# Second-pass scores one by one, weighting in two halves of queries, zero products in the last unit of an attention kernel

### What is the reference?

```python
def _L0_attn_ref(x, qkv_w, qkv_b, proj_w, proj_b):
    ...
    scores = jnp.einsum('bhqe,bhke->bhqk', q, k) * scale
    attn = jax.nn.softmax(scores, axis=-1)
    out = jnp.einsum('bhqk,bhke->bhqe', attn, v)
    ...
x = x + _L0_attn_ref(_layernorm(x, axis=-1), L0_attn_qkv_w, L0_attn_qkv_b, L0_attn_proj_w, L0_attn_proj_b)
```

### Which lines change?

Each second-pass score has its own wait for its bank and its own signal to ScalarE, so the signal counts steps instead of pairs. The weighting of a key tile is done in two halves of 256 queries, the first between scores 0 and 1 of the next tile, the second after score 3. In the last unit two zero products of 512 columns are issued in every tile but the first (`WARM` was 0 before).

```diff
@@ -39,7 +39,7 @@
 LEAD = 10
 HOLE = 1
 BURST = 16
-WARM = 0
+WARM = 1
 PART_RING = 4
 P_RING = 2
 
@@ -1076,7 +1076,7 @@
                 if u + 1 < UNITS:
                     load_maxima(sp, u + 1)
                 if u + CHUNKS < UNITS:
-                    sp.wait_ge(s2_ready, (u + 1) * SLOTS)
+                    sp.wait_ge(s2_ready, (u + 1) * STEPS)
                     load_q(sp, u + CHUNKS, q_loaded[u % CHUNKS])
                 if u % CHUNKS == CHUNKS - 1 and u // CHUNKS + 2 < GROUPS:
                     load_k(sp, u // CHUNKS + 2, slice(0, T), k_loaded[u // CHUNKS % 2])
@@ -1155,32 +1155,32 @@
                                             start=True, stop=True)
                 last.then_inc(s1_ready, 1)
 
-            def scores(u, n):
-
-
-                kt, p = n // 2, n % 2
-                if n == 0:
+            def scores(u, s):
+
+
+                kt, p, b = s // GH, s % GH // 2, s % 2
+                if s == 0:
                     pe.wait_ge(max_loaded, DMAS_M * (u + 1))
-                for b in range(2):
-                    s = 2 * n + b
-                    if u * STEPS + s >= len(S2B):
-                        pe.wait_ge(exped, u * STEPS + s - len(S2B) + 1)
-                for b in range(2):
-                    rows = slice(64 * b, 64 * b + ROWS_M)
-                    last = nc.tensor.matmul(m.ps[:, bank(u, 2 * n + b), :], k[u // CHUNKS % 2][rows, p, kt * P:(kt + 1) * P],
-                                            q[rows, u % CHUNKS, p, :], start=True, stop=True)
-                last.then_inc(s2_ready, 1)
-
-            def weigh(u, kt):
-
-                if kt == 0 and u >= 1:
+                if u * STEPS + s >= len(S2B):
+                    pe.wait_ge(exped, u * STEPS + s - len(S2B) + 1)
+                rows = slice(64 * b, 64 * b + ROWS_M)
+                nc.tensor.matmul(m.ps[:, bank(u, s), :], k[u // CHUNKS % 2][rows, p, kt * P:(kt + 1) * P],
+                                 q[rows, u % CHUNKS, p, :], start=True, stop=True).then_inc(s2_ready, 1)
+
+            def weigh(u, kt, part):
+
+
+                if part == 0 and kt == 0 and u >= 1:
                     pe.wait_ge(out_stored, u)
-                pe.wait_ge(exped, u * STEPS + (kt + 1) * GH)
+                if part == 0:
+                    pe.wait_ge(exped, u * STEPS + (kt + 1) * GH)
+                t = slice(part * CHUNK // 2, (part + 1) * CHUNK // 2)
                 for h in range(GH):
-                    last = nc.tensor.matmul(m.ps[32 * h:32 * h + VC, AVB, :], values[:, u // CHUNKS, kt, h, :],
-                                            ex[kt % P_RING][:, h, :], start=(kt == 0), stop=(kt == TILES - 1),
+                    last = nc.tensor.matmul(m.ps[32 * h:32 * h + VC, AVB, t], values[:, u // CHUNKS, kt, h, :],
+                                            ex[kt % P_RING][:, h, t], start=(kt == 0 and part == 0), stop=(kt == TILES - 1),
                                             skip_group_check=True)
-                last.then_inc(av_done, 1)
+                if part == 1:
+                    last.then_inc(av_done, 1)
 
             def ahead(u, n):
                 at = u + 1 + (n + LEAD) // SLOTS
@@ -1223,17 +1223,23 @@
             keep_warm(BURST)
             for u in range(UNITS):
                 for kt in range(TILES):
-                    scores(u, 2 * kt)
+                    at, tile = (u, kt - 1) if kt >= 1 else (u - 1, TILES - 1)
+                    scores(u, GH * kt)
+                    if at >= 0:
+                        weigh(at, tile, 0)
+                    scores(u, GH * kt + 1)
+                    scores(u, GH * kt + 2)
                     ahead(u, 2 * kt)
-                    if kt >= 1:
-                        weigh(u, kt - 1)
-                    elif u >= 1:
-                        weigh(u - 1, TILES - 1)
-                    scores(u, 2 * kt + 1)
+                    if u == UNITS - 1 and kt >= 1:
+                        keep_warm(WARM)
+                    scores(u, GH * kt + 3)
+                    if at >= 0:
+                        weigh(at, tile, 1)
                     ahead(u, 2 * kt + 1)
-                    if kt >= 1:
+                    if u == UNITS - 1 and kt >= 1:
                         keep_warm(WARM)
-            weigh(UNITS - 1, TILES - 1)
+            for n in range(2):
+                weigh(UNITS - 1, TILES - 1, n)
 
         @block.scalar
         def _(act):
@@ -1266,8 +1272,7 @@
                 for kt in range(TILES):
                     for h in range(GH):
                         s = kt * GH + h
-                        if h % 2 == 0:
-                            act.wait_ge(s2_ready, u * SLOTS + s // 2 + 1)
+                        act.wait_ge(s2_ready, u * STEPS + s + 1)
                         if h == 0 and u * TILES + kt >= P_RING:
                             act.wait_ge(av_done, u * TILES + (kt - P_RING + 1))
                         nc.scalar.activation(ex[kt % P_RING][:, h, :], m.ps[:, bank(u, s), :], ACT.Exp).then_inc(exped, 1)
```

### What does the profiler show before the change?

One profiled execution on the slowest core, in us unless ns is written; L12 is line 12 of the kernel. 1 busy time (PEld: TensorE's weight loads), 2 busy tenths in 40 slices (PEclk: granted clock), 3 DMA queues, 4 the chain that ended last, 5 costly groups with the idle time before them and its releaser, 6 DMA issues. The chain is left out here.

```text
span 1890.0 us, 22105 instructions
## 1 busy us (share of the span) xinstructions
PE 1536.2 (81%) x7342; PEld 738.4 (39%) x7342; DVE 1357.6 (72%) x1888; ACT 852.0 (45%) x1492; POOL 241.6 (13%) x146
## 2 busy tenths in 40 slices
PE   6986798888888888888888798899994356489999
PEld 3433333333333333333321443366662122256665
DVE  5776788888888888888830477656656999746554
ACT  2432217777777777777765244322223000042222
POOL 2223700000000000000000022211101324301110
PEclk8998669999999999999975899899996667799999
DMA  6000410001000100000000000000000000000000
GB/s 167 3 0 1 135 21 7 7 7 22 14 7 7 27 9 7 7 7 2 1 1 0 1 1 0 1 1 0 0 1 0 1 0 0 1 1 6 6 4 8
DMA packets 19971, 23.02 MB, mean 12 GB/s; under 512 B 2941, under 2 KB 13993, under 8 KB 19497
## 3 DMA queue, kind: packets, MB, share of 16 engines
q1 hardware_dynamic: 19880, 21.88, 4.7%
HBM read 16.36 MB, written 5.24 MB: 11 GB/s over the span
## 5 line engine op out<-in xcount | busy, mean ns | idle before, releaser
L1306 DVE TENSOR_REDUCE mx<-ps 128x2 f32<-128x1024 f32 x512 | 621.9, 1225 | 107.3 <-PE ps L1154 95.7
L1170 PE MATMUL ps<-q,k 35*128 35x512 f32 x1024 | 268.1, 513 | 140.1 <-ACT xn L1273 71.7
L1273 ACT ACTIVATE xT<-ps 128x512 f32<-128x512 f32 x512 | 277.9, 595 | 166.6 <-PE ps L1170 166.5
L1273 ACT ACTIVATE xn<-ps 128x512 f32<-128x512 f32 x512 | 278.2, 596 | 102.4 <-PE ps L1170 102.4
L1170 PEld LDWEIGHTS ps<-q,k 35*128 35x128 f32 x1024 | 106.7, 190 | 452.4 <-ACT xT L1273 223.7
L1154 PE MATMUL ps<-k,q 33*128 33x512 f32 x1024 | 225.8, 430 | 10.7 <-ACT outs L1264 8.4
L859 ACT ACTIVATE silu<-ps 128x512 f32<-128x512 f32 x144 | 85.3, 596 | 265.3 <-PE ps L832 261.9
L1154 PEld LDWEIGHTS ps<-k,q 33*128 33x128 f32 x1024 | 166.0, 308 | 28.8 <-DVE mx L1306 18.6
L894 DVE TENSOR_TENSOR hid<-ps,silu 128x512 f32<-128x512 f32 x144 | 97.8, 690 | 90.4 <-PE ps L836 88.7
L832 PE MATMUL ps<-xT,ew 128*128 (+1 forms) x288 | 150.4, 604 | 6.5 <-PEq L1664 4.8
L491 POOL TENSOR_TENSOR rstd<-var,neg_half 128x4 f32<-128x4 f32 x16 | 16.2, 1014 | 1073.6 <-DVE var L391 1073.6
(11 more groups left out here) (239 smaller groups left out, 1722.8 us busy)
## 6 DMA issues: line engine op xcount, KB each, us to landing
q<-q_halves SPq DMA_DIRECT2D x128, 32.0 KB
q<-neg_turned SPq DMA_DIRECT2D x256, 1.0 KB
k<-k_halves SPq DMA_DIRECT2D x24, 128.0 KB
ew<-in_L_ffn_w_dram SPq DMA_DIRECT2D x2, 1024.0 KB, 6.8
q_halves<-outs SPq DMA_DIRECT2D x4, 512.0 KB, 3.3
k_halves<-outs SPq DMA_DIRECT2D x4, 512.0 KB, 5.1
wraw<-in_L_ffn_w_dram SPq DMA_DIRECT2D x3, 512.0 KB, 5.4
k<-k_halves SPq DMA_DIRECT2D x16, 64.0 KB
```

The lines of the kernel that those rows point to most:

```text
L1170: last = nc.tensor.matmul(m.ps[:, bank(u, 2 * n + b), :], k[u // CHUNKS % 2][rows, p, kt * P:(kt + 1) * P], q[rows, u % CHUNKS, p, :], sta ...
L1273: nc.scalar.activation(ex[kt % P_RING][:, h, :], m.ps[:, bank(u, s), :], ACT.Exp).then_inc(exped, 1)
L1306: nc.vector.reduce_max(mx[:, 2 * p:2 * p + 2, qt, kc], m.ps[:, S1B[i % 2]:S1B[i % 2] + 2, :], AX.X)\
```

### How fast was the old version?

| | us |
|---|---|
| time, median of 3 runs (lowest to highest) | 1896.66 (1894.06 to 3246.35) |
| profiled execution, its time | 1891.69 |
| its span | 1890.0 |
| TensorE busy | 1536.2 (81%) |
| VectorE busy | 1357.6 (72%) |
| ScalarE busy | 852.0 (45%) |
| 500 to 860 us: TensorE, VectorE, ScalarE busy, of 360 us | 293.55, 305.99, 270.23 at clock 1.00 |
| 980 to 1000 us: TensorE, VectorE, ScalarE busy, of 20 us | 15.98, 0.00, 10.99 at clock 0.50 |

### What did the forecast say?

TensorE's issue order and the score–exponential loop were taken to set the pace, VectorE close behind. A 2.8 us tile instead of 2.92 gave -28 us, the last unit -2 us: 1867 us, range 1838 to 1915.

### What happened to the run time?

New time over old: 0.997, so close to no change.

The changed kernel takes 1889.57 us (median of 12 executions, 1887.0 to 1895.02), the kernel before 1895.25 us beside it. The ratio is 0.997, with a 95% interval of 0.9959 to 0.9982: faster by 0.3%, or about 6 us.

A forecast was written before the change was run, and what follows sets the result against it.

The forecast's parts named there:

- fill what the reordering frees: Last unit, clock already fallen: zero products fill TensorE time the reordering frees, so only -2 us is counted.
- they come too late to hold the clock: Last unit: the zero products start only after the clock has fallen; some 19 tiles run at half clock, 4.13 us each.
- The -20 us that the prediction named for a raised clock: Last unit: should the zero products raise the clock, 15 tiles give another -20 us.
- The steady tile: Steady stretch at full clock: a key tile goes from 2.92 us to 2.8 us, 0.12 us less.
- TensorE's own sum: Steady tile: 2 x 0.65 + 2 x 0.55 us, plus 0.1 to 0.2 for lost partners, 2.5 to 2.6 us.
- scores that lose their partner: Steady tile, TensorE: scores no longer issued in pairs add 0.1 to 0.2 us.
- The second fill of the half weightings: Steady tile, TensorE: each half weighting takes 0.55 us, half of 0.98 and some fill.
- The loop of the forecast: Steady tile: half weighting 0.55, score 1 to exponential 0.47, three exponentials 1.6, wake-up 0.15: 2.77 us.
- From tile to stretch: Steady stretch: 0.12 us less on some 237 tiles at full clock gives -28 us.
- The rival for a slower kernel: Steady tile: single scores run alone, TensorE needs 3.1 us, about 1940 us; slower by over 2% had chance 0.17.

### Why was the prediction wrong?

The forecast was 1867 us, some 30 us less: 28 us from the steady tiles and 2 us from the end of the attention. Measured were 1889.57 us, 5.7 us less than the 1895.25 us of the kernel before. By the traces, the stretch behind the first pass accounts for 13.6 us of the gap (11.6 us more instead of 2 us less) and the steady tiles for 11.3 us (16.7 us instead of 28 us).

**The step that failed: the zero products.** The prediction said that they "fill what the reordering frees", for -2 us in all behind the first pass. In truth that stretch grew from 85.1 to 96.7 us, and this is the main cause of the small result: with the zero products alone taken out, the changed kernel took 1868.35 us instead of 1889.57 us, 1.4% less than before the change. At half clock the new order left TensorE no gap that they could fill. They lengthened a tile from 3.82 to 5.20 us: 0.54 us each, and one of them stood between scores that otherwise run side by side, for another 0.3 us. Fifteen such tiles are 21 us. The prediction had priced a zero product by the idle time of the old order. That the kernel without zero products came within 2 us of the forecast is luck: its steady stretch gave 16.9 us and the stretch behind it 11.0 us, not 28 us and 2 us.

**That they come too late to hold the clock: right.** The clock fell between 954 and 956 us, about nine microseconds after the first pass had ended (945.3 us) and before the first zero product (963.9 us). With TensorE busy for 20.00 of 20 us it then stayed at 0.50. Begun where the first pass ends, two zero products a tile kept it at 1.00 to the end of the attention, and the kernel took 1852.31 us, 16.0 us less than with no zero products at all. The -20 us that the prediction named for a raised clock could nearly be had, by where they begin.

**The steady tile: right in size, and wrong, by little, in what bounds it.** Forecast were 2.8 us, from a loop of half weighting, score and three exponentials (2.77 us), with TensorE's own sum at 2.5 to 2.6 us. Measured are 2.78 us, but as TensorE's sum: it waits for nothing in the tile. The term that was too small is the 0.1 to 0.2 us for scores that lose their partner. It is 0.34 us: with scores kept side by side, the half weightings and single waits left as in the change, the tile took 2.44 us at full clock. The second fill of the half weightings was about right (2 x 0.55 us against 0.98 us).

The loop of the forecast is there all the same, and nearly as long. Just behind the first pass, while the clock is still full, the changed kernel runs the same order without first-pass pairs, and there the loop does set the pace. Two first half weightings and the exponentials between them:

```profile
949.04 0.62 PE L1179 MATMUL ps<-xT,values 128*9 128x256 f32 x8 [0.46 <-ACT xT L1278]
...
950.12 1.58 ACT L1278 ACTIVATE xn<-ps 128x512 f32<-128x512 f32 x3 [0.65 <-PE ps L1167]
...
951.76 0.62 PE L1179 MATMUL ps<-xn,values 128*9 128x256 f32 x8 [0.46 <-ACT xn L1278]
```

The tile takes 2.72 us, TensorE waits 0.46 us for ScalarE in it, and the half weighting starts 0.06 us after the last exponential has ended (951.70 us). In a steady tile it starts 0.12 us after (the last exponential ends at 604.00 us, the half weighting starts at 604.12 us), so the loop has only about 0.06 us to spare. Its terms came out as half weighting 0.54 us, score to exponential 0.53, three exponentials 1.58 and wake-up 0.06; the prediction had 0.55, 0.47, 1.6 and 0.15. Of the 0.34 us that the lost partners cost, TensorE could therefore have gained no more than that in this order; the 2.44 us belong to an order in which score 1 does not stand behind the half weighting, which shortens the loop too.

The Trainium skill says, on the page "TensorE: Matmul & The Clock Gate", in the part "Packing small matmuls — row/col tiling", that products whose operands lie in different row groups of the array run at the same time. This case's trace agrees: two scores in the two halves of the rows take 0.34 us from their start to the start of what follows (601.89 to 602.23 us), one alone 0.32 us (602.46 to 602.78 us).

**From tile to stretch: overstated.** A gain of 0.12 us a tile on 237 tiles was to give 28 us; the stretch gave 16.7 us (687.7 to 671.0 us). The output copies of two successive units were 46.78 us apart before (603.14 to 649.92 us), 16 x 2.92 us; after, 45.55 us (595.09 to 640.64 us), which is 16 x 2.78 us and 1.1 us on top. About 0.35 us of that is TensorE's wait for the output copy (4.5 us in the 13 units between 300 and 900 us). Some 0.6 us more come from one place in each unit where two first-pass pairs stand in one half tile and none in the next:

```profile
577.23 1.24 PE L1154 MATMUL ps<-k,q 33*128 33x512 f32 x4
...
578.31 0.40 PE L1167 MATMUL ps<-q,k 35*128 35x512 f32 x1
```

These four products take 1.08 us where a pair takes 0.47 us, and the two tiles there 3.41 and 2.72 us (first half weightings at 575.23, 578.64 and 581.36 us). Before, the second pair filled TensorE's idle time (the wait behind it was 0.25 us instead of 0.55 us). With no idle time left, what a unit has beyond its steady tiles adds to the time; the prediction counted steady tiles only.

**The rival for a slower kernel** (single scores run alone, 0.4 us each for two of them, 3.1 us a tile, 1940 us) had the right mechanism and too high a price: a score alone costs 0.32 us, and scores 1 and 2 still run side by side.

So the outcome is the steady gain of 16.7 us less 11.6 us behind the first pass: 5.1 us for the attention by the traces, 5.7 us for the whole kernel by the medians. Without the zero products the stretch behind the first pass would have given another 11 us (74.1 us), because the new order shortens a half-clock tile from 4.13 to 3.82 us, and because the clock, in that execution, held until 960 us, 16 us after the end of the first pass.

### What carries over to other kernels?

Work that is only there to hold a clock must begin while the clock is still full, and it costs its full length, and the overlap that it breaks, wherever the engine has no gap for it. When products that share the array are pulled apart to shorten a wait, price each one alone and compare the engine's new sum with the wait that is saved. A steady tile's gain should be multiplied only after looking at what a unit adds beyond its steady tiles, above all where the change takes away the idle time that had hidden it.

### What did the runs show of the hardware that was not expected?

- Being busy did not bring the clock back here: TensorE was busy for 20.00 of 20 us in the last unit, with scores, half weightings and zero products one behind the other, and the granted clock stayed at 0.50 (1.2 GHz) until after the attention (at 1040 to 1050 us still 0.50).
- The clock can fall with hardly an idle moment. With the scores kept side by side (half weightings, no zero products, a first pass two half tiles further ahead) it fell from 1.00 to 0.50 at about 278 us, where TensorE was busy for 2.00 of each 2 us; its longest wait since the clock had risen was 0.22 us. Three executions of four ended near 2190 us, at mean clocks below 0.70, and one at 1753.52 us, at 0.923. The Trainium skill, on the page "TensorE: Matmul & The Clock Gate", in the part "HAM oscillation — how this bites in real kernels", puts the falls that it describes down to waits for transfers. With the shorter lead such a wait stood ahead of the fall (TensorE waited 1.32 us for row maxima until 312.69 us and was at half clock from about 315 us on), which does not show that it was the cause; with the longer lead no such wait stood ahead of it.
- A faster tile outran the transfer of the row maxima: at 2.78 us a tile TensorE waited for them 0.2 us at most, at 2.44 us a tile 1.32 us, once, before the clock fell.
